# One 32-row TensorE tile for each head in three self-attention stages, and filler matmuls where TensorE waits

## The chip, the core and the metric

The kernel runs on one core of a Trainium2 chip. A core has five engines that run side by side and wait for each other through semaphores: TensorE (PE; its weight loads are listed apart as PEld), VectorE (DVE), ScalarE (ACT), GpSimd (POOL) and SyncE (SP), whose queue issues most DMAs. TensorE writes only into PSUM, which has eight banks of 128 x 512 floats. The metric is the device time of one execution in microseconds (us); lower is better.

## The reference

A decoder of four layers over `x` of 2 x 512 tokens x 128 features, with a context of 77 tokens for each batch element. Each layer is self-attention, cross-attention (in layer 0 a memory and convolution step) and a feed-forward part (experts with a router in layers 0 and 2, a ternary matrix in layer 1, a gated mixture in layer 3), each followed by residual and layer norm. The change is about the self-attentions of layers 0, 2 and 3, which have 16 heads of depth 8:

```python
def _L3_attn_ref(x, w_qkv, b_qkv, w_fc, b_fc):
    ...
    qkv = x @ w_qkv + b_qkv                      # 2 x 512 x 384, 16 heads of 8 features
    q, k, v = ...
    q = _rope(q); k = _rope(k)
    scores = jnp.einsum('bhtd,bhsd->bhts', q, k) / jnp.sqrt(jnp.float32(D))
    attn = jax.nn.softmax(scores, axis=-1)       # layer 2: causal mask first
    out = jnp.einsum('bhts,bhsd->bhtd', attn, v)
    out = jnp.transpose(out, (0, 2, 1, 3)).reshape(Bs, Ts, C)
    return out @ w_fc + b_fc
```

## The kernel before, in words

The program is a row of stages, each an `nc.Block` that all engines enter and leave together. Each engine has its own queue, written out by hand in this order; nothing is reordered by a planner. A layer is: `norm_stage` (L365), `project_stage` (L512), `attention_stage` (L963) or `wide_stage` (layer 1, L597, not changed), `norm_stage`, `cross_stage` (L1252), `norm_stage`, then `route_stage` (L1491) and `expert_stage` (L1659), `ternary_stage` (L1899) or `gated_stage` (L1793), and `norm_stage`. Here the stages between the large ones (norms, routes, projections) are called chains: one engine hands a small result to the next, and TensorE does a few matmuls or transposes and waits.

**Precision.** Queries and keys are kept as a sum of two fp32r parts, hi and lo, so that a score is q_hi k_hi + q_lo k_hi + q_hi k_lo. These three products stand under each other in the contraction.

**`attention_stage` before.** A unit is a batch element and a group of four heads (32 features): eight units. For a unit the queries stand once as 96 rows (three parts of 32 features, tile `QM`) and the keys four times (tile `KS`), once for each head, with the other heads' features put to zero. ACT (`build_first`, L1206 and L1207) copies the queries and builds the first head's keys, POOL (L1039) the other three. In a unit each head j and each of four blocks of 128 tokens gives one maxima matmul (L1056, 96 rows, 512 keys into banks 0 to 2), whose row maximum DVE takes (L1153); DVE splits the maxima in hi and lo (L1161, L1162), TensorE transposes them (L1075), ACT writes them into 8 more rows of `QM` (L1198). Then 16 score matmuls (L1087, 128 rows, banks 3 to 5) give scores less the maximum, ACT takes the exponential (L1217) into `probs`, and after each four of them TensorE multiplies by the values (L1102: four heads in four 32-column tiles of the array, each plain fp32 and so two instructions, bank 6). ACT copies the result (L1224), TensorE turns it (L1112), DVE divides by the sum (L1173 to L1177). The maxima of unit u+1 run between the scores of unit u; the first unit's 16 maxima run before all scores. In the causal stage (layer 2) products shrink to the keys that can be seen, and after each maxima and each score matmul a bf16 matmul of 128 columns over the whole array (`identb`, L1059 and L1090) adds the mask to the same bank.

The matmul's tile of the array follows from its operands: 96 or 128 rows take the whole array, and `b2` in `expert_stage` (L1720, 16 rows) takes a 32-row tile.

**Constants.** `marked_rows` (L281) writes the rows of `KS` that meet the maxima, on DVE in the first stage and in `ternary_stage` (behind it there `gate_spread`, L290), on POOL in layer 3's `project_stage`.

## Time and profile before

| what | value |
|---|---|
| three runs | 1936.77, 1938.4, 1951.3 us; median 1938.4 |
| profiled execution: span of the program's instructions | 1932.0 us |
| its own time | not listed apart from the span; the median run is 6.4 us above it |
| busy, share of the span: PE, PEld, DVE, ACT, POOL | 79%, 51%, 64%, 47%, 28% |
| mean granted TensorE clock | 0.857 of 2.4 GHz |
| attention stages of layers 0, 2, 3 (first to last instruction) | 40.7 to 184.9, 1055.3 to 1181.8, 1665.8 to 1808.4 us |

The profile has the hardware's record of one execution. A row of a timeline gives start in us, length in us, engine, line, operation, tiles out<-in, the matmul's rows*columns of the stationary operand and the moving operand's partitions x elements; "x8" is eight such instructions in a row, and what stands in brackets is idle time before it and what ended it. The starts of matmuls are recorded, their ends are modelled, so the pace of TensorE is read from start to start. A granted clock of 1.0 is 2.4 GHz and 0.5 is 1.2 GHz.

### The profile page before, as it was taken

To read this page: it belongs to the slowest core of one execution; us is meant where nothing else is said; L and a number is where in the kernel's file an instruction comes from. 1 tells how busy PE (TensorE), PEld (TensorE's weight loads), DVE (VectorE), ACT (ScalarE), POOL (GpSimd) and SP (SyncE) were. 2 spreads that over 40 slices of the span, in tenths; PEclk is the share of its full clock that TensorE was granted. 3 is DMA by queue.
4 is the path that set the end of the run, shared out by engine and by line. 5 is a ranking of instruction groups with operands and counts; after the bars stand their busy time and mean duration, and the time that the engine had idled before them with its cause. 6 is when DMAs were issued, how large, how long until landed. Compare 5 with 4: busy or idle time off the path is not lost. (4 is left out here: it accounts for less than half of the span.)

```text
span 1932.0 us, 20771 instructions
## 1 busy us (share of the span) xinstructions
PE 1533.5 (79%) x6779; PEld 981.2 (51%) x6779; DVE 1240.5 (64%) x2558; ACT 909.6 (47%) x1617; POOL 541.3 (28%) x410
## 2 busy tenths in 40 slices
PE   3887599986988888887954997978696967699767
PEld 2443477762444444456842554766474755344433
DVE  4664699983677777745555554746676967666344
ACT  2665477772333333332322563435565756266422
POOL 2221233310233333322222231314243422422110
PEclk8899599995999999997756897968887978699769
DMA  6000111101222232200012000002010100200000
GB/s 199 17 1 1 66 35 43 34 1 39 60 67 67 67 72 67 67 20 4 1 44 49 17 1 7 1 4 73 11 44 12 33 1 1 66 1 1 1 1 11
DMA packets 28560, 63.09 MB, mean 33 GB/s; under 512 B 6667, under 2 KB 9125, under 8 KB 27941
## 3 DMA queue, kind: packets, MB, share of 16 engines
q1 hardware_dynamic: 28021, 60.59, 11.6%
q10 hardware_dynamic: 432, 1.18, 0.3%
q8 instruction: 55, 0.90, 0.2%
q14 instruction: 52, 0.43, 0.1%
HBM read 26.62 MB, written 0.52 MB: 14 GB/s over the span
## 5 line engine op out<-in xcount | busy, mean ns | idle before, releaser
L1153 DVE TENSOR_REDUCE neg_max<-bank 128x1 f32<-128x512 f32 (+3 forms) x384 | 215.5, 617 | 142.7 <-PE bank L1056 89.8
L1217 ACT ACTIVATE probs<-bank 128x512 f32<-128x512 f32 (+3 forms) x384 | 192.4, 544 | 116.4 <-PE bank L1087 76.0
L1730 PE MATMUL bank<-operands,KS 128*128 128x512 f32 x768 | 224.5, 402 | 12.7 <-DVE operands L1770 12.6
L1770 DVE TENSOR_TENSOR operands<-att_feat,operands 128x512 fp32r<-128x512 f32 x256 | 223.8, 874 | 0.4
L1780 DVE TENSOR_TENSOR att_feat<-att_feat,bank 128x512 f32<-128x512 f32 x256 | 175.3, 685 | 50.5 <-ACT att_feat L1754 40.6
L1713 PE MATMUL bank<-QM,KS 128*128 128x512 f32 x512 | 206.6, 407 | 0.0
L1056 PE MATMUL bank<-KS,QM 96*128 96x512 f32 (+3 forms) x384 | 161.9, 472 | 43.4 <-ACT KS L1207 36.4
L1039 POOL TENSOR_SCALAR KS<-att_feat,consts 96x512 fp32r<-96x512 f32 x72 | 111.3, 1560 | 295.8 <-PE bank L1087 152.1
L1730 PEld LDWEIGHTS bank<-operands,KS 128*128 128x128 f32 x768 | 140.4, 188 | 57.7 <-DVE operands L1770 29.0
L1087 PE MATMUL bank<-QM,KS 128*128 128x512 f32 (+3 forms) x384 | 148.0, 419 | 24.3 <-ACT QM L1198 22.1
L1742 ACT CAST operands<-att_feat 128x512 fp32r<-128x512 f32 x256 | 156.8, 612 | 9.4 <-DVE att_feat L1780 9.4
L1056 PEld LDWEIGHTS bank<-KS,QM 96*128 96x128 f32 x384 | 77.9, 209 | 130.0 <-DVE neg_max L1153 68.2
L1754 ACT ACTIVATE att_feat<-bank,bias_buf 128x512 f32<-128x512 f32 x128 | 88.1, 688 | 71.4 <-PE bank L1713 67.9
L797 ACT ACTIVATE probs<-bank 128x512 f32<-128x512 f32 x128 | 76.1, 598 | 96.2 <-PE bank L715 94.9
L1713 PEld LDWEIGHTS bank<-QM,KS 128*128 128x128 f32 x512 | 100.7, 197 | 27.8 <-issue 3.0
L1754 ACT ACTIVATE att_feat<-bank,cols 128x512 f32<-128x512 f32 x128 | 88.2, 689 | 41.0 <-PE bank L1713 41.0
L1713 PE MATMUL bank<-x_lo,KS 128*128 128x512 f32 x256 | 104.2, 407 | 0.0
L864 DVE TENSOR_REDUCE neg_max<-bank 128x1 f32<-128x512 f32 x128 | 81.2, 664 | 31.7 <-PE bank L697 31.5
L1087 PEld LDWEIGHTS bank<-QM,KS 128*128 128x128 f32 x384 | 72.4, 197 | 57.5 <-ACT QM L1198 29.7
L944 POOL TENSOR_TENSOR v_aug<-v_aug,probs 128x1024 f32<-128x1024 f32 x32 | 75.4, 2357 | 81.3 <-ACT probs L797 81.0
L1102 PE MATMUL bank<-probs,v_aug 128*32 128x512 f32 (+3 forms) x768 | 92.1, 551 | 3.7 <-ACT probs L1217 3.7
L944 POOL TENSOR_TENSOR v_aug<-probs 128x1024 f32<-128x1024 f32 x16 | 37.8, 2365 | 188.3 <-ACT probs L797 188.3
(299 smaller groups left out, 2878.5 us busy)
## 6 DMA issues: line engine op xcount, KB each, us to landing
probs<-in_experts SPq DMA_DIRECT2D x32, 512.0 KB, 3.4
KS<-operands SPq DMA_DIRECT2D x96, 128.0 KB, 2.4
att_feat<-operands SPq DMA_DIRECT2D x63, 128.0 KB, 2.9
sel<-operands SPq DMA_DIRECT2D x48, 128.0 KB, 2.4
QM<-operands SPq DMA_DIRECT2D x24, 128.0 KB, 2.4
gate_parts<-operands SPq DMA_DIRECT2D x24, 128.0 KB, 2.4
weights<-in_weights SPq DMA_DIRECT2D x1, 2560.0 KB, 16.4
weights<-in_weights SPq DMA_DIRECT2D x1, 1992.0 KB, 8.1
```

The source lines that it names most:

```text
L944: pool.tensor_tensor(sum_buf[:, slot(u), :, :], exps[:, 0, :, :] if kt == 1 else sum_buf[:, slot(u), :, :], exps[:, kt, :, :], ALU.add).th ...
L1039: pool.tensor_scalar(KS[0:96, s, j, :], k_base(g)[0:96, tok], K("stack")[0:96, j:j + 1], None, ALU.mult).then_inc(*built.up())
L1056: ins = pe.matmul(bank[:, MX_BANKS[n % NX], 0:keys], query_op(u, j)[kr, q * P:(q + 1) * P], key_op(u, j)[kr, 0:keys], start=True, stop=True)
L1087: ins = pe.matmul(st[:, lo:S], key_op(u, j)[:, kt * P:(kt + 1) * P], query_op(u, j)[:, lo:S], start=True, stop=True)
L1153: ins = dve.tensor_reduce(o, bank[:, MX_BANKS[n % NX], 0:keys], X_AXIS, ALU.max, negate=True)
L1217: act.activation(probs[:, kt % 2, j, lo:S], bank[:, ST_BANKS[m % NS], lo:S], ACT.Exp, scale=scale).then_inc(*exp_done.up())
L1713: ins = pe.matmul(bank[:, i % 3, :], weight_part(n, w)[:, fs], halves(x, hf), start=(at == 0), stop=(at == 2))
L1730: ins = pe.matmul(bank[:, 6 + hf, :], weight_part(n, w)[:, fs], h_part[:, m % 4, x, :].bitcast(F32R), start=False, stop=(n == first + expe ...
L1742: act.copy(h_part[:, i % 4, 0, :].bitcast(F32R), h_buf[:, i % 3, :]).then_inc(*hi_ok.up())
L1754: act.activation(g_buf[:, i % 3, :], bank[:, i % 3, :], ACT.Gelu, bias=bias).then_inc(*gelu_done.up())
L1770: dve.tensor_tensor(h_part[:, i % 4, 1, :].bitcast(F32R), h_buf[:, i % 3, :], h_part[:, i % 4, 0, :], ALU.subtract).then_inc(*lo_ok.up())
L1780: ins = dve.tensor_tensor(h_buf[:, i % 3, :], g_buf[:, i % 3, :], bank[:, 4 + k % 2, :], ALU.mult)
```

## The change

In the three self-attentions each head gets its own 32 rows, partitions 32j to 32j+31: 8 features, and for each feature the three parts and one free row. The query tile (`x_lo`) has zeros in the free rows and `KS` ones; all three parts are laid out by strided DMAs from `parts`, all on SP's queue. The matmuls for maxima and scores read 32 rows (`row_group(j)`). The negative maxima (hi and lo) go into two columns a head of `max_cols`, are transposed with 128 columns, and DVE adds them to the queries from PSUM (`join_maxima`), which writes the free rows of `QM`. The builds on POOL and ACT are gone, as are the constant rows. Maxima now run 20 steps ahead of the scores (`LEAD`), through all units, and the head of a maxima matmul is (j + 2) mod 4 beside score head j.

`keep_clock(pe, n, to)` issues n bf16 matmuls of 128 x 128 by 512 columns over the whole array into a PSUM bank nobody reads. They stand in front of waits of TensorE in the norm, route, cross, memory and ternary stages, 24 at the start of an attention, two behind each of the first 20 maxima matmuls, later one ahead of each fourth (causal: each second) maxima matmul, and one behind each of the last 19 score matmuls. `project_stage` gains three memsets on POOL, 5,632 elements a partition.

```diff
-    max_parts = sb("max_parts", [P, QT, 8], F32R)
...
-            pool.memset(KS[:, :, :, :].bitcast(F32), 0.0)
-            pool.memset(QM[:, :, :].bitcast(F32), 0.0)
...
-            dve.wait_ge(*init_done.at(1))
-            marked_rows(dve)
...
+    warm_stream = K("l1_cos").bitcast(BF16).rearrange("p (n two) -> p n two", two=2)[:, :, 1]
+
+    def keep_clock(pe, n, to):
+
+        for _ in range(n):
+            pe.matmul(bank[:, to, :], identb[:, :], warm_stream, start=True, stop=True, skip_group_check=True)
...
+                        keep_clock(pe, 7, 7)
                         pe.wait_ge(*x_done.at(hf + 1))
                         for q in range(QT):
                             ins = pe.transpose(bank[:, 2 + hf, q * P:(q + 1) * P], x_tok[:, hf * QT + q, :], ident)
                         ins.then_inc(*xt_done.up())
+                    keep_clock(pe, 3 if hat is None else 0, 7)
                 for hf in range(2 if hat is not None else 0):
+                    keep_clock(pe, 8, 7)
...
-            if restore:
-                @block.gpsimd
-                def _(pool):
-                    pool.memset(QM[96:128, :, :].bitcast(F32), 0.0)
-                    marked_rows(pool)
+            @block.gpsimd
+            def _(pool):
+                pool.memset(x_lo[:, :].bitcast(F32), 0.0)
+                pool.memset(max_cols, 0.0)
+                pool.memset(KS[:, :, :, :].bitcast(F32), 1.0)
...
+        NG = QT * NJ
+        MX_BANKS, ST_BANKS, PVB, MISC = (0, 1, 2), (3, 4, 5), 6, 7
         NX, NS = len(MX_BANKS), len(ST_BANKS)
-        NG = QT * NJ
-        PVB, MISC = 6, 7
-        LEAD = 4
-        LAST = NG - LEAD
-        TURN = LAST + 3
-        START = 1
-        COPY, RESULT, FLUSH = 2, 5, 9
-
-        def maxima_of(n):
-
-            a, w = n - START, LAST - START
-            return range(a * NG // w, (a + 1) * NG // w) if 0 <= a < w else range(0)
-
-        (mx_done, mx_used, mp_done, mt_done, m_ready, st_done, exp_done, pv_done, o_ready, ot_done, on_done,
-         fl_done, fl_used, built, first_built) = (signals(n) for n in (
-             "mx_done", "mx_used", "mp_done", "mt_done", "m_ready", "st_done", "exp_done", "pv_done", "o_ready",
-             "ot_done", "on_done", "fl_done", "fl_used", "built", "first_built"))
-
-        GROUPS_AT_ONCE = 3
-        base_loaded = [signals(f"base_loaded{i}") for i in range(GROUPS_AT_ONCE)]
+        LEAD = NG + 4
+        TURN, JOIN = 13, 14
+        VALUES, COPY, RESULT, FLUSH = 2, 3, 6, 9
+        Q_STACK, K_STACK = ("q_hi", "q_lo", "q_hi"), ("k_hi", "k_hi", "k_lo")
...
+        def q_base(u):
+            return x_lo[:, (u % 2) * HF:(u % 2 + 1) * HF]
+
+        def q_full(u):
             return QM[:, u % 2, :]
 
-        def q_base(g):
-            return att_feat[:, 1 + g % GROUPS_AT_ONCE, :]
-
-        def k_base(g):
-            return att_feat[:, 1 + GROUPS_AT_ONCE + g % GROUPS_AT_ONCE, :]
-
-        Q_STACK, K_STACK = ("q_hi", "q_lo", "q_hi"), ("k_hi", "k_hi", "k_lo")
-
-        def load_base(eng, g, base, names):
-            for blk, name in enumerate(names):
-                eng.dma_start(base[32 * blk:32 * blk + 32, :], parts[name][32 * g:32 * g + 32, :].bitcast(F32)
-                              ).then_inc(*base_loaded[g % GROUPS_AT_ONCE].up(16))
-
-        def flush_of(u):
-            return units[u][1] == 3
+        def keys_of(g):
+            return KS[:, g // 2, 2 * (g % 2):2 * (g % 2) + 2, :].rearrange("p a n -> p (a n)")
+
+        def keys(u):
+            return keys_of(units[u][1])[:, tokens(u)]
+
+        def row_group(j):
+            return slice(32 * j, 32 * j + 32)
+
+        def max_tile(n):
+            u, i = divmod(n, NG)
+            q, j = divmod(i, NJ)
+            return u, q, (j + 2) % NJ
...
+                def load_queries(u):
+                    g = units[u][1]
                     if u >= 2:
-                        pool.wait_ge(*st_done.at((u - 1) * NG))
-                    for j in range(1, 4):
-                        pool.tensor_scalar(KS[0:96, s, j, :], k_base(g)[0:96, tok], K("stack")[0:96, j:j + 1],
-                                           None, ALU.mult).then_inc(*built.up())
+                        sp.wait_ge(*q_joined.at(u - 1))
+                    for c, name in enumerate(Q_STACK):
+                        sp.dma_start(q_base(u)[c:P:4, :].bitcast(F32),
+                                     parts[name][32 * g:32 * g + 32, tokens(u)].bitcast(F32)
+                                     ).then_inc(*q_loaded[u % 2].up(16))
+
+                def load_keys(g):
+                    for c, name in enumerate(K_STACK):
+                        sp.dma_start(keys_of(g)[c:P:4, :].bitcast(F32),
+                                     parts[name][32 * g:32 * g + 32, :].bitcast(F32)
+                                     ).then_inc(*k_loaded[g].up(16))
+
+                load_queries(0)
+                load_keys(0)
+                load_queries(1)
+                for g in range(1, 4):
+                    load_keys(g)
+                for u in range(2, NU):
+                    load_queries(u)
...
+                def max_step(n):
+                    u, q, j = max_tile(n)
+                    if n % NG == 0:
+                        pe.wait_ge(*q_loaded[u % 2].at(48 * (u // 2 + 1)))
+                        if u < 4:
+                            pe.wait_ge(*k_loaded[u].at(48))
                     if n >= NX:
                         pe.wait_ge(*mx_used.at(n - NX + 1))
-                    keys = (q + 1) * P if causal else S
-                    kr = slice(0, 96)
-                    ins = pe.matmul(bank[:, MX_BANKS[n % NX], 0:keys], query_op(u, j)[kr, q * P:(q + 1) * P],
-                                    key_op(u, j)[kr, 0:keys], start=True, stop=True)
+                    if n >= LEAD and n % (2 if causal else 4) == 0:
+                        keep_clock(pe, 1, MX_BANKS[n % NX])
+                    r, n_keys = row_group(j), (q + 1) * P if causal else S
+                    ins = pe.matmul(bank[:, MX_BANKS[n % NX], 0:n_keys], q_base(u)[r, q * P:(q + 1) * P],
+                                    keys(u)[r, 0:n_keys], start=True, stop=True)
                     if causal:
...
                 def turn_maxima(u):
                     pe.wait_ge(*mp_done.at(u + 1))
-                    misc_free(pe, u - 1)
+                    if u >= 2:
+                        pe.wait_ge(*on_done.at(u - 1))
+                    if u >= 5:
+                        pe.wait_ge(*fl_used.at(1))
                     for q in range(QT):
-                        ins = pe.transpose(bank[0:8, MISC, q * P:(q + 1) * P], max_parts[:, q, :].bitcast(F32), ident)
+                        ins = pe.transpose(bank[:, MISC, q * P:(q + 1) * P], max_cols[:, q, :], ident)
...
-                        pe.wait_ge(*m_ready.at(u + 1))
+                        pe.wait_ge(*q_joined.at(u + 1))
...
+                    ins = pe.matmul(st[:, lo:S], keys(u)[r, kt * P:(kt + 1) * P], q_full(u)[r, lo:S], start=True,
+                                    stop=True)
...
+                keep_clock(pe, 24, PVB)
+                for n in range(LEAD):
+                    max_step(n)
+                    keep_clock(pe, 2, PVB)
+                    if n == NG - 1:
+                        keep_clock(pe, 3, PVB)
+                        turn_maxima(0)
+                keep_clock(pe, 5, PVB)
                 for u in range(NU):
                     for n in range(NG):
                         scores(u, n)
-                        if n % NJ == 1 and u * QT + n // NJ >= 1:
+                        if u * NG + n + LEAD < NU * NG:
+                            max_step(u * NG + n + LEAD)
+                        elif u * NG + n + LEAD == NU * NG:
+                            pe.wait_ge(*mx_used.at(NU * NG))
+                        else:
+                            keep_clock(pe, 1, MX_BANKS[0])
+                        if n % NJ == VALUES and u * QT + n // NJ >= 1:
                             values(*divmod(u * QT + n // NJ - 1, QT))
-                        if u + 1 < NU:
-                            for i in maxima_of(n):
-                                max_step(u + 1, i)
                         if n == RESULT and u >= 1:
                             turn_result(u - 1)
-                        if n == FLUSH and u >= 1 and flush_of(u - 1):
-                            flush(u - 1)
+                        if n == FLUSH and u == 4:
...
+                def join_maxima(u):
+                    dve.wait_ge(*mt_done.at(u + 1))
+                    if u >= 2:
+                        dve.wait_ge(*st_done.at((u - 1) * NG))
+                    dve.tensor_tensor(q_full(u), q_base(u).bitcast(F32), bank[:, MISC, :], ALU.add
+                                      ).then_inc(*q_joined.up())
...
+                for n in range(LEAD):
+                    reduce_step(n)
+                    if n == NG - 1:
+                        split_maxima(0)
+                join_maxima(0)
                 for u in range(NU):
                     for n in range(NG):
-                        if u + 1 < NU:
-                            for i in maxima_of(n):
-                                reduce_step(u + 1, i)
+                        if u * NG + n + LEAD < NU * NG:
+                            reduce_step(u * NG + n + LEAD)
                         if n == RESULT and u >= 1:
                             normalise(u - 1)
-                        if n == LAST - 1 and u + 1 < NU:
+                        if n == NG + NG - LEAD - 1 and u + 1 < NU:
                             split_maxima(u + 1)
+                        if n == JOIN and u + 1 < NU:
+                            join_maxima(u + 1)
...
-                def maxima_rows(u):
-                    act.wait_ge(*mt_done.at(u + 1))
-                    act.copy(QM[96:104, u % 2, :], bank[0:8, MISC, :]).then_inc(*m_ready.up())
-
-                def build_first(u):
-                    b, g = units[u]
-                    s, tok = u % 2, slice(b * S, (b + 1) * S)
-                    act.wait_ge(*base_loaded[g % GROUPS_AT_ONCE].at(96 * (g // GROUPS_AT_ONCE + 1)))
-                    if u >= 2:
-                        act.wait_ge(*st_done.at((u - 1) * NG))
-                    act.copy(QM[0:96, s, :], q_base(g)[0:96, tok]).then_inc(*first_built.up())
-                    act.activation(KS[0:96, s, 0, :], k_base(g)[0:96, tok], ACT.Copy, scale=K("stack")[0:96, 0:1]
-                                   ).then_inc(*first_built.up())
...
+                keep_clock(pe, 12, 0)
...
+                    keep_clock(pe, 6, 7)
...
+                keep_clock(pe, 16, 7)
                 pe.wait_ge(*g_done.at(1))
                 for t in range(NT):
                     ins = pe.transpose(bank[0:16, 4 + t // QT, (t % QT) * P:(t % QT + 1) * P], gates[:, t, :], ident)
                 ins.then_inc(*gt_done.up())
+                keep_clock(pe, 14, 7)
...
+                keep_clock(pe, 8, 7)
...
-                constant_rows(dve)
+                gate_spread(dve)
 
             @block.tensor
             def _(pe):
+                keep_clock(pe, 16, 7)
                 pe.wait_ge(*wt_in.at(1))
                 pe.transpose(bank[:, 0, 0:P], tern_f[:, :], ident).then_inc(*wt_done.up())
                 for hf in range(2):
+                    keep_clock(pe, 12 if hf == 0 else 2, 7)
...
```

## Rows read from the trace of the kernel before

**Rows 1.** Windows by stage: us from and to, length, busy (count) by engine, clock, DMA.

```profile
54.60:167.00 112.40, 101.03 (x492) 47.06 (x492) 75.28 (x144) 75.39 (x139) 27.84 (x18) 0.98 0.03 8
446.60:485.00 38.40, 27.18 (x42) 10.16 (x42) 12.21 (x18) 5.72 (x10) 4.11 (x8) 0.50 0.25 59
878.90:986.30 107.40, 96.62 (x466) 83.95 (x466) 53.27 (x71) 29.85 (x53) 25.90 (x18) 0.67 0.01 2
1193.90:1283.60 89.70, 78.88 (x466) 66.94 (x466) 53.67 (x71) 29.55 (x53) 25.96 (x18) 0.82 0.02 4
1400.60:1462.60 62.00, 59.62 (x236) 44.63 (x236) 49.10 (x68) 39.81 (x66) 26.78 (x20) 0.90 0.11 35
1487.60:1545.70 58.10, 55.63 (x236) 42.58 (x236) 49.10 (x68) 39.82 (x66) 26.79 (x20) 0.96 0.12 37
```

**Rows 2.** Timeline of PE, layer 0 attention: first maxima, first scores, last unit's scores.

```profile
42.00 9.54 PE L1056 MATMUL bank<-KS,QM 96*128 96x512 f32 x16 [11.20 <-ACT KS L1207]
...
54.64 1.22 PE L1087 MATMUL bank<-QM,KS 128*128 128x512 f32 x2 [0.66 <-ACT QM L1198]
...
167.48 0.73 PE L1087 MATMUL bank<-QM,KS 128*128 128x512 f32 x2 [1.10 <-ACT QM L1198]
```

**Rows 3.** Timelines of PE, then DVE, near 104 us, layer 0 attention.

```profile
103.55 1.06 PE L1102 MATMUL bank<-probs,v_aug 128*32 128x512 f32 x8
104.55 0.50 PE L1056 MATMUL bank<-KS,QM 96*128 96x512 f32 x1
104.88 0.40 PE L1087 MATMUL bank<-QM,KS 128*128 128x512 f32 x1
...
105.08 3.08 DVE L1153 TENSOR_REDUCE neg_max<-bank 128x1 f32<-128x512 f32 x5 [4.21 <-PE bank L1056]
```

**Rows 4.** The page, costliest groups: busy, mean ns of one, idle before, releaser.

```profile
L1780 DVE TENSOR_TENSOR att_feat<-att_feat,bank 128x512 f32<-128x512 f32 x256 | 175.3, 685 | 50.5 <-ACT att_feat L1754 40.6
```

**Rows 5.** Waits from 1068 to 1167 us, causal stage: total us, times, longest.

```profile
DVE neg_max L1153 <- PE bank L1059: 41.7, 35, 3.7
```

**Rows 6.** Timeline of PE, causal stage: unit's first score, two maxima, next unit's first.

```profile
1083.23 0.49 PE L1087 MATMUL bank<-QM,KS 128*128 128x512 f32 x1 [0.66 <-ACT QM L1198]
...
1085.67 0.42 PE L1056 MATMUL bank<-KS,QM 96*128 96x384 f32 x1
...
1085.97 0.47 PE L1056 MATMUL bank<-KS,QM 96*128 96x512 f32 x1
...
1097.11 0.50 PE L1087 MATMUL bank<-QM,KS 128*128 128x512 f32 x1 [0.66 <-ACT QM L1198]
```

**Rows 7.** Timeline of PE, experts of layer 2: a 16-row matmul among 128-row ones.

```profile
1574.16 0.39 PE L1713 MATMUL bank<-x_lo,KS 128*128 128x512 f32 x1
1574.39 0.39 PE L1713 MATMUL bank<-QM,KS 128*128 128x512 f32 x1
1574.70 1.98 PE L1720 MATMUL bank<-q_feat,weights 16*128 16x512 f32 x4
1576.61 0.50 PE L1713 MATMUL bank<-QM,KS 128*128 128x512 f32 x1
1576.95 0.39 PE L1713 MATMUL bank<-x_lo,KS 128*128 128x512 f32 x1
```

**Rows 8.** Timeline of PE, gated stage: plain fp32 matmuls of 512 columns, whole array.

```profile
1884.86 1.02 PE L1815 MATMUL bank<-x_feat,weights 128*128 128x512 f32 x2
1885.71 1.02 PE L1816 MATMUL bank<-x_feat,weights 128*128 128x512 f32 x2
```

**Rows 9.** Timelines of PE and DVE in chain stages: a norm, two of a router, constant rows.

```profile
1182.24 3.75 PE L405 MATMUL bank<-weights,att_feat 128*128 128x128 f32 x16 [1.08 <-PEq L1019]
...
1557.43 3.55 PE L1526 MATMUL bank<-weights,x_feat 128*128 128x4 f32 x16 [1.06 <-PEq L381]
1565.33 1.88 PE L1531 MATMUL bank<-consts,gates 128*16 128x128 f32 x8 [4.36 <-DVE gate_sum L1578]
...
1011.82 3.31 DVE L284 TENSOR_SCALAR KS<-o_sums,consts 32x512 fp32r<-32x512 f32 x8
```

145 lines of the change are left out of this document (43 added, 102 removed).

## The prediction

> **What bounds the kernel now.** I read the windows by stage first, then the timelines inside the stages that the change touches. TensorE is the engine to watch in all large stages: in the experts it is busy 59.62 of 62.0 us, in the first attention, once scores run, 101.03 of 112.4, while DVE and ACT have 75 each [rows 1]. Clock matters where it is low: the two cross stages run the same work in 107.4 and 89.7 us at mean clocks of 0.67 and 0.82, two expert stages in 62.0 and 58.1 us at 0.90 and 0.96 [rows 1]. A clock of 0.67 means that (1 - 0.67) x 2 x 107.4 = 71 us were at the low level (1.2 GHz); the other stage has 32 us. So 39 us of low clock cost 17.7, or 0.46 us each; for the experts it is (12.4 - 4.6) us for 3.9, or 0.5.
>
> The attentions differ. In layer 0 the scores start at 54.64, the last of eight units at 167.48: 112.84 / 7 = 16.1 us a unit [rows 2]. A score or maxima matmul takes 0.24 us of TensorE, a group of value matmuls 1.0 (103.55 to 104.55) [rows 3], so a unit has 32 x 0.24 + 4 x 1.0 = 11.7 us of these; DVE has 16 maxima at (3.08 - 0.68) / 4 = 0.60 us from start to start (0.68 being the length of one, by 75.28 us for mostly 108 of them, [rows 1, 3]), 9.6 us. No engine is full: the rest goes into turns, where scores wait for the maxima rows and for the 1.1 us of [rows 2]. The causal unit takes 1097.11 - 1083.23 = 13.88 us, and there TensorE leaves almost no gap but 0.66 us [rows 6], while DVE waits for it 41.7 us over seven units [rows 5]. So causal attention is bound by TensorE's queue, the others by turns.
>
> **The price that decides: changing the tile.** A matmul of 32 rows stands in another tile than `identb` (fillers, mask), the transposes and the values. The trace has the same change at the 16-row matmul of the experts [rows 7]: it starts 0.31 us after its predecessor (usual 0.23), four plain fp32 ones take 1.91 us up to the next (4 x 0.43 = 1.72 by [rows 8], as (1885.71 - 1884.86) / 2), and the first full one after it holds 0.34 in place of 0.23. One visit there and back costs 0.08 + 0.19 + 0.11 = 0.38 us. The mask is bf16, whose weights may load faster, and part of a pair's present time is its own weight load; so I take 0.30 to 0.38 for a visit between 32-row and full matmuls; the low end of the range is 0 (short matmuls of other types need not behave like the row), the high end 0.45. I take 0.30 for the causal pair, 0.36 elsewhere, since the 16-row tile is the nearest row.
>
> The Trainium skill, "TensorEngine Tiling (Array Packing)", Key Properties, speaks against this change: going to another tiling mode, not merely to another tile, drains TensorE. It gives no time; taken at the row's 0.38 for all visits it makes the causal sum below 0.08 x 32 x 8 = 20 us dearer.
>
> **Causal attention (layer 2).** Before, maxima of 384 and mask take 1085.97 - 1085.67 = 0.30 us, and over 128 to 512 columns the mean is about 0.27 [rows 6]; 32 pairs make 8.7 us. After, each pair is a visit: 0.27 + 0.30 = 0.57, x 32 = 18.2. (A filler, bf16 of 512 columns, is in no row; one pass of the two that plain fp32 makes in 0.43 is 0.22.) Values with their own visits stay 3.5 (13.88 - 8.7 - 0.66 - two turns of 0.5), transposes 0.9, 8 fillers x 0.22 = 1.7. A unit is 24.3 us for 13.9. POOL's and ACT's builds go, but they hid behind TensorE. The front: 20 maxima, each 0.57 + 2 x 0.22 = 1.0, make 20, plus 2.2 for eight fillers and a turn, from 1056.6 + 0.9: first score at 1079.7 (was 1068.6). Then 108 of 128 score steps, 6.75 units, 164; the last 20 steps 0.79 each, 15.7, and 4.4 for values, 4 for the last result. End at 1268 where it was 1181.8: **+87 us**. Between visits of 0.2 and 0.45 it is +60 to +125; at 0 it is about +10, since fillers are added to a full queue.
>
> **Plain attentions (layers 0 and 3).** First the load: SP alone issues six DMAs where SP and ACT had three each, but no build follows, so I leave the first matmul at 42.4 (was 42.0, [rows 2]). In the front each maxima stands between pairs of fillers: 0.24 + 0.36 + 0.43 = 1.03 us, above DVE's 0.60, so 20 take 20.6, and 3.1 for fillers and turn: first score at 66.1 (was 54.64), with four more maxima done. In the steady part, four steps hold 8 matmuls of 32 rows, a filler (0.22 + 0.36) and values (1.0 + 0.2). Neighbours in different row tiles and banks can overlap; the four value matmuls of [rows 3], in column tiles, do so, as eight take 1.0 us, where eight plain fp32 of 512 columns one after another would take 3.4 by [rows 8]. I count the eight as 1.0 in place of 1.9. That is 2.8 us, x 4 = 11.2, and 1.4 for transposes. DVE has 9.6 + 0.69 for the join ([rows 4]; a new step of the same form) + 1.1 for split and division: 11.4. Neither hides all of the other; I take 13.5 a unit. 6.75 x 13.5 = 91, end of steady part at 157. The last 20 steps each carry a filler and its visit: 0.24 + 0.58 = 0.82, 16.3 in all, + 5.3 values + 4.5 end: 183.3 against 184.9. So **-1.6 each, -3 for both**: what the maxima gain in the middle goes into front and tail. The same with fully serial matmuls: a unit is 4 x (1.9 + 0.58 + 1.2) + 1.4 = 16.1, with waits 17, so +22 each. The Trainium skill, "TensorE: Matmul & The Clock Gate", Measured speedup vs the span model, gives 3.07 for four row tiles of 512 columns; by it the eight would be 0.6 us and the unit DVE's 11.4 plus waits, 12.5, an estimate of 7 us less a stage. No row of 32-row tiles at once exists here.
>
> **Chains.** Fillers keep the clock at the high level, as long as it works. Terms:
> - Norms (17): half of 3.75 us stands ahead of DVE's first half, and drops from 1.9 to 0.95 as the clock doubles; the last four transposes, 0.9 to 1.1 us by the router's eight of 1.88, lose about 0.45 [rows 9]. Some norms are warm already or have no product: -1.1 each, and fillers that outlast a wait give 0.3 back: -14.
> - Routers (6): 3.55 becomes 1.8, and 1.88 becomes 1.06 [rows 9]: -2.5. Sixteen fillers are 3.5 us inside a wait of 4.36 [rows 9]: covered, at the high clock only (6.8 at the low one). -14.
> - Experts: 28 us of low clock in five stages by the windows, at 0.5 us: -14 [rows 1].
> - Cross: the first to the speed of the second, 17.7, and little in the others: -20 [rows 1]. Nothing holds the clock inside, so 0 to -40.
> - `wide_stage`: 38.4 us at 0.50 with 27.18 busy [rows 1] could lose 13; nothing fills its waits, so -7. Projections, three, -2 each; gated and memory -2.
> - Constant rows: 3.31 us off the end of the ternary stage [rows 9], and 1 off the first. `project_stage`'s memsets are 5,632 elements on POOL, hidden behind TensorE's and DVE's 11 us at least.
>
> Sum: -14 - 14 - 14 - 20 - 7 - 6 - 2 - 4 = **-81**, bounds -35 and -115.
>
> **Total.** 87 - 3 - 81 = +3 on the profiled span of 1932.0. The page gives no other time of that execution; the median run is 6.4 us above the span, and I add them: 1932 + 3 + 6.4 = 1941; I say 1943 as the clock will not hold in every chain. This case alone: 1905 to 1985.
>
> **Rivals.**
> 1. *Changing tiles is cheap* when both sides are fp32r or bf16, the row's price being one of plain fp32. For: only plain fp32 stands on the visit's side in [rows 7]. Against: the matmuls before and after it there are fp32r and pay too. Then the causal stage gives +10, the plain ones: front 12.5 + 1.5 us, units 12.3, tail 17, end at 156, -28 each; total 10 - 56 - 81 = -127, **1811**; with weaker chains 1835.
> 2. *Slower: row tiles don't overlap*, in `scores` next to `max_step`. The pair's two weight loads and matmuls then stand in line, +22 in each plain attention: 1943 + 47 = **1990**. It decides from a unit of 14.5 us on. For: no fp32r matmuls overlap anywhere here. Against: the values do.
> 3. *The fillers don't hold the clock.* Then the 81 are not gained, and sixteen fillers of 0.43 outlast the 4.36 by 2.5: 6 x 5 + 17 = +47. 1938 + 84 + 47 = **2069**. Against: in the experts the clock holds with waits between matmuls.
>
> **Chances.** Forecast 0.46, rival 1 0.27, rival 2 0.20, rival 3 0.05, else 0.02. One per cent, 19 us, is about what a measurement of this kernel can tell from no change. Faster by more: all of rival 1 and a fifth of the forecast, 0.36. Slower by more: rivals 2 and 3 and a third of the forecast, 0.42. Within: 0.22. Range: from rival 1's 1811 to beyond rival 2's 1990, 1808 to 2005; the likeliest case alone has 1905 to 1985.
>
> **What would show it.** Causal stage: starts from a 32-row matmul to its mask and on; a pair at 0.55 or more confirms the price, below 0.35 refutes it; the stage's length 190 to 230 us. Plain stages: starts of score and maxima neighbours 10 ns apart or 0.24; first score near 66. Chains: routers' 16 matmuls at 1.8 us, granted clock near 1 from norm to norm. The prediction is wrong if the causal stage is under 150 us, or if the clock stays low in routes and norms.

## The result: slower by 4.9%

The kernel after takes 2040.53 us (median of 4 runs, 2036.41 to 2044.31), the kernel before, run beside it, 1939.11 (1936.77 to 1951.3): a ratio of 1.0492, 95% interval 1.0444 to 1.0539. The profiled span is 2040.4 us against 1932.0, so +108.4. The forecast was 1943 and the range ended at 2005. The prediction was wrong. Executions of one kernel differ by the clock that they are granted: the four of run 1 below take 2014.16 to 2075.6 us with mean clocks of 0.803 to 0.772.

The page after, costliest groups (line, engine, operation, operands, count | busy, mean ns of one | idle before and what ended it), and its row of the granted clock in 40 slices:

```profile
PEclk9799999988999999966885555787899999899979
...
L1140 DVE TENSOR_REDUCE neg_max<-bank 128x1 f32<-128x512 f32 (+3 forms) x384 | 228.0, 621 | 220.1 <-PE bank L1046 170.2
L1199 ACT ACTIVATE probs<-bank 128x512 f32<-128x512 f32 (+3 forms) x384 | 196.2, 547 | 359.9 <-PE bank L1072 218.8
L351 PE MATMUL bank<-consts,identb 128*128 128x512 bf16 x897 | 276.7, 426 | 18.6 <-PEq L516 15.0
```

The two engines that read the scores wait 170 and 219 us for the two **mask** matmuls (L1046, L1072). Those stand only in the causal attention, and there the clock row has its fives. Windows of after (from and to, length, busy (count) of PE, PEld, DVE, ACT, POOL, clock, DMA share, GB/s), the first in layer 0, the others inside the causal stage:

```profile
54.60:167.00 112.40, 105.72 (x566) 38.37 (x575) 82.85 (x155) 68.28 (x128) 0.00 (x0) 0.91 0.04 11
1043.00:1067.50 24.50, 24.19 (x104) 9.61 (x103) 10.85 (x25) 1.79 (x3) 0.00 (x0) 1.00 0.16 43
1067.50:1111.90 44.40, 43.69 (x137) 18.00 (x138) 11.36 (x24) 9.54 (x21) 0.00 (x0) 0.50 0.02 5
1149.40:1214.30 64.90, 63.55 (x208) 27.07 (x210) 17.11 (x40) 13.69 (x31) 0.00 (x0) 0.50 0.03 7
1296.00:1315.00 19.00, 17.08 (x105) 7.12 (x103) 1.10 (x4) 8.29 (x20) 0.00 (x0) 1.00 0.00 1
```

The clock is full in the front, where pairs of fillers stand between the products, falls at 1067.5, soon after the first scores (1063.81), stays at 0.50 but for four short stretches, and comes back in the tail, at 1296.2. TensorE was **busy 43.69 of 44.40 us** while it was low: no wait let it fall.

Length of each kind of stage, from its first instruction to the next stage's, with the microseconds at the low clock in brackets:

| stage | before | after | change | predicted |
|---|---|---|---|---|
| causal attention | 126.9 (21) | 273.4 (215) | +146.5 | +87 |
| attention, layer 0 | 144.5 (18) | 142.8 (21) | -1.7 | -1.6 |
| attention, layer 3 | 142.9 (18) | 134.3 (0) | -8.6 | -1.6 |
| norms | 204.2 | 199.4 | -4.8 | -14 |
| routers | 87.6 | 80.9 | -6.7 | -14 |
| experts | 435.8 | 429.7 | -6.1 | -14 |
| cross | 218.0 | 220.8 | +2.8 | -20 |
| wide | 410.2 | 406.8 | -3.4 | -7 |
| projections | 68.6 | 67.0 | -1.6 | -6 |
| gated, memory | 58.7 | 56.6 | -2.1 | -2 |
| ternary, first block | 33.7 | 28.0 | -5.7 | -4 |

So +136 from the attentions and -28 from all the rest, where +84 and -81 were predicted. Nearly all of the error lies in two terms: the causal stage is 60 us too cheap in the sum, and the fillers' gain is 53 us too large.

Single matmuls: the causal stage of before (three rows, from a product to the next one with a mask between), then after: layer 0 (four), the causal stage at the high clock (four), and at the low one (three); start, length, line, tile, shape:

```profile
1084.70 0.47 PE L1087 MATMUL bank<-QM,KS 128*128 128x512 f32 x1
...
1085.06 0.36 PE L1056 MATMUL bank<-KS,QM 96*128 96x256 f32 x1
...
1085.30 0.48 PE L1087 MATMUL bank<-QM,KS 128*128 128x512 f32 x1
```

```profile
100.55 0.50 PE L1069 MATMUL bank<-QM,KS 32*128 32x512 f32 x1
100.55 0.49 PE L1043 MATMUL bank<-KS,x_lo 32*128 32x512 f32 x1
100.55 0.49 PE L1069 MATMUL bank<-QM,KS 32*128 32x512 f32 x1
100.98 0.40 PE L351 MATMUL bank<-consts,identb 128*128 128x512 bf16 x1
...
1065.10 0.50 PE L1069 MATMUL bank<-QM,KS 32*128 32x512 f32 x1
1065.53 0.23 PE L1072 MATMUL bank<-causal_st,identb 128*128 128x128 bf16 x1
1065.68 0.38 PE L1043 MATMUL bank<-KS,x_lo 32*128 32x256 f32 x1
1066.00 0.23 PE L1046 MATMUL bank<-causal_s,identb 128*128 128x128 bf16 x1
...
1239.89 0.68 PE L1043 MATMUL bank<-KS,x_lo 32*128 32x384 f32 x1
1240.50 0.29 PE L1046 MATMUL bank<-causal_s,identb 128*128 128x128 bf16 x1
1240.72 0.68 PE L1069 MATMUL bank<-QM,KS 32*128 32x384 f32 x1
```

The reader is to see three things. Products of different row tiles start together (100.55 three times, and the next filler 0.43 us later): the tiles overlap. At the high clock a 512-column product and its mask hold the array 1065.68 - 1065.10 = 0.58 us and a 256-column one 1066.16 - 1065.68 = 0.48 (the next product starts at 1066.16); in the trace of before such pairs take 1085.06 - 1084.70 = 0.36 and 1085.30 - 1085.06 = 0.24. The visit costs **0.22 to 0.24 us**. At the low clock a pair with 384 columns takes 1240.72 - 1239.89 = 0.83, where before took 0.30 [rows 6]: 2.8 times as much. That is twice 0.30 and 0.23 more: by this row the pair's own work doubles and the visit costs the same at either clock.

Unit times, from one join of the maxima (the DVE step between two units) to the next: 13.9 us in the causal stage before, 30.3 to 35.2 after, 35.2 in a stretch wholly at the low clock. In layer 0 it was 16.1 and is 13.1, but for two units of 15.5 and 17.2 in which the clock fell.

### The profile page after: what moved, and what is told of

The parts are those of the page before. It is cut to its first block and busy times, and to the rows that moved or that the text cites. A ratio compares the mean times of both kernels' runs of the same rounds, so it can differ in the third digit from the quotient of the medians.

```text
span 2040.4 us, 22449 instructions
## 1 busy us (share of the span) xinstructions
PE 1804.5 (88%) x7676; PEld 1036.3 (51%) x7742; DVE 1263.3 (62%) x2566; ACT 872.6 (43%) x1545; POOL 428.0 (21%) x333
## 5 line engine op out<-in xcount | busy, mean ns | idle before, releaser
L1140 DVE TENSOR_REDUCE neg_max<-bank 128x1 f32<-128x512 f32 (+3 forms) x384 | 228.0, 621 | 220.1 <-PE bank L1046 170.2
L351 PE MATMUL bank<-consts,identb 128*128 128x512 bf16 x897 | 276.7, 426 | 18.6 <-PEq L516 15.0
L1043 PE MATMUL bank<-KS,x_lo 32*128 32x512 f32 (+3 forms) x384 | 170.3, 531 | 11.2 <-issue 6.3
L1069 PE MATMUL bank<-QM,KS 32*128 32x512 f32 (+3 forms) x384 | 176.6, 529 | 3.1 <-DVE neg_max L1140 1.8
L351 PEld LDWEIGHTS bank<-consts,identb 128*128 128x128 bf16 x963 | 94.6, 103 | 139.1 <-issue 78.2
L1069 PEld LDWEIGHTS bank<-QM,KS 32*128 32x128 f32 x384 | 72.4, 211 | 101.7 <-ACT probs L1199 46.9
L1083 PE MATMUL bank<-probs,v_aug 128*32 128x512 f32 (+3 forms) x768 | 111.2, 658 | 0.9 <-ACT probs L1199 0.7
L1688 PEld LDWEIGHTS bank<-QM,KS 128*128 128x128 f32 x512 | 97.7, 191 | 26.8 <-ACT att_feat L1729 3.0
L1043 PEld LDWEIGHTS bank<-KS,x_lo 32*128 32x128 f32 x384 | 70.1, 210 | 75.4 <-issue 63.4
L856 DVE TENSOR_REDUCE neg_max<-bank 128x1 f32<-128x512 f32 x128 | 81.3, 665 | 31.0 <-PE bank L689 30.8
L936 POOL TENSOR_TENSOR v_aug<-v_aug,probs 128x1024 f32<-128x1024 f32 x32 | 75.5, 2358 | 81.2 <-ACT probs L789 80.9
```

The costliest lines, as they stand in the source:

```text
L351: pe.matmul(bank[:, to, :], identb[:, :], warm_stream, start=True, stop=True, skip_group_check=True)
L1043: ins = pe.matmul(bank[:, MX_BANKS[n % NX], 0:n_keys], q_base(u)[r, q * P:(q + 1) * P], keys(u)[r, 0:n_keys], start=True, stop=True)
L1069: ins = pe.matmul(st[:, lo:S], keys(u)[r, kt * P:(kt + 1) * P], q_full(u)[r, lo:S], start=True, stop=True)
L1083: ins = pe.matmul(bank[32 * j:32 * j + 32, PVB, lo:S], v_aug[:, b * QT + kt, 4 * g + j, :], probs[:, kt % 2, j, lo:S], start=(kt == 0), st ...
L1140: dve.tensor_reduce(neg_max[:, u % 2, q, j:j + 1], bank[:, MX_BANKS[n % NX], 0:n_keys], X_AXIS, ALU.max, negate=True).then_inc(*mx_used.up())
L1688: ins = pe.matmul(bank[:, i % 3, :], weight_part(n, w)[:, fs], halves(x, hf), start=(at == 0), stop=(at == 2))
```

## The experiments

The theory behind the runs (A in most of the texts below): the causal stage pays twice, a visit of 0.23 us for each mask, and a clock that this stream of visits brings down although TensorE is never idle. The last part holds only in part, as run 5 shows. The rivals (B): the fillers are the load; or the visits are dearer in a full stream and the clock is a bystander; or fillers in the chains bring nothing.

**1. No filler at all.** `for _ in range(n)` in `keep_clock` becomes `range(0)`.

> The changed kernel with no filler matmul anywhere. If the 146 us that causal attention lost come from changing tiles alone (0.23 us a visit from the changed kernel's trace, 32 x 8 visits = 59 us at the high clock) and from a clock that falls because of these changes, the causal stage stays near 250 us (the 64 + 16 fillers' own time is 15 to 35 us less) and the total is 1939 + 120 to 135 - 5 = 2054 to 2070 with the chains back at their old lengths, or lower if fillers cost the plain attentions more than they give: there the front of 20 maxima goes at DVE's 0.60 us and the first score comes about 10 us earlier, the tail loses 8 us, so 125 us a plain stage, total about 2010. If the fillers are what costs the causal stage, it is under 180 us here.

Measured: 2014.16, 2055.15, 2071.3 and 2075.6 us, before beside it 1940.02; the profile is that of 2055.15. Its causal stage takes 255.8 us with 246 at the low clock. So the fillers do not make the loss: without them the stage is still 129 us longer than before, and the shortest of the four runs is 74 us over before. Against the kernel after (2036.41 to 2044.31) one run is shorter and three are longer, so these runs do not say what the fillers are worth in total. The chains go back to their times of before. The clock falls in the plain stages too, and costs time there: in layer 3 (85 us low, 142.9 us for 134.3) the units that are wholly low take 15.5 and 19.3 us where the later ones take 12.6. Layer 0 has 60 us low and still takes 135.5, as long as run 7 has it at the high clock, because its front without fillers is shorter: the first score comes 16.0 us after the stage's start instead of 22.1.

**2. The fillers of the chains alone.** The kernel before with the `keep_clock` calls of norms, routers, cross, memory, projection and ternary stages, and nothing else.

> The kernel before with the fillers of the norm, route, cross, memory and ternary stages only; attentions as before. By the stage ledger of the two traces the chains and the large stages behind them gave 28 us, of them about 6 from the dropped constant rows and builds, which stay here: expected 1939 - 22 = 1917. If the gain of the chains in the changed kernel came from elsewhere (shifted clock windows), this is 1939 within 6 us.

Measured: 1895.49 us (1886.13 to 1907.93), ratio 0.9774, interval 0.9712 to 0.9835. The fillers are the good half of the change: -44 us by the medians, -26 by the profiled execution (1906.1 against 1932.0), whose ledger is: experts -12.7, projections -6.4, norms -3.7, routers -2.8, gated -1.9, cross -1.4, wide -0.4, attentions +3.6. It gave more than the 22 us that the text expects.

**3. Row tiles in layers 0 and 3 only**, with those fillers; the causal attention in its old form.

> Fillers in the chains, 32-row tiles and their fillers in the two plain attentions, causal attention with whole-array operands as before. If causal attention is the whole loss, this is 2040.5 - 146.5 = 1894, plus about 3 for the constant rows that the causal stage needs again: 1897. If part of the loss sits elsewhere (SBUF traffic, DMA queue, plain attentions), it stays above 1920.

Measured: 1910.53 us (1906.79 to 1923.3), ratio 0.9843 (0.9809 to 0.9878). It lies between the two values of its text, 1897 and 1920: the causal stage is nearly all of the loss, and there is no gain over run 2. Layer 3 is shorter by 9.7 us, but layer 0 had 38 us at the low clock and took 150.0, and the second cross attention fell into the long form of the first (107.7 us with 65 low, where it has 88.9 with 26).

**4. The masks behind both products.** Score product, maxima product, then both masks:

```diff
+                    if causal and held:
+                        held.pop()()        # the mask of the scores, kept back
                     if causal:
                         ins = pe.matmul(... identb[:, :], causal_s[:, :], ...)
```

> The changed kernel, in causal attention with the score and maxima products of a step next to each other and then both mask matmuls: half of the visits, and products in different row tiles side by side. Theory A: at the high clock a step costs 0.6 us in place of 1.0, the unit 16 to 18 us, and the stage 150 to 175 us if the clock holds with half of the changes; at 0.5 it would be near 230. Theory B: the clock stays at 0.5 in most of the stage and it is 200 us or more.

Measured: 2015.22 us in one run, before beside it 1947.27; causal stage 242.0 us, 188 of them low, units 25 to 30 us. 31 us less than after, with fewer visits and 27 us less at the low clock; the clock fell all the same. The stage is over the 200 us that the text names for B, and near the 230 that it gives A at the low clock, so it does not decide between them.

**5. The mask in the head's own rows**, so that no mask is a visit (three quarters of each mask are left out). The filler of each second step, the transposes and the values still change the tile.

```diff
-   ... identb[:, :], causal_s[:, :], start=False
+   ... identb[r, :], causal_s[r, :], start=False
```

> The changed kernel, but the causal mask matmul reads only the 32 rows of its head's tile, so it adds a quarter of the mask (another result) and there is no change of tile between a product and its mask. Theory A (changing tiles empties the array, costs 0.23 us a visit and lets the clock fall): the clock stays at 1.0 through most of causal attention and the stage falls from 273 to 115 to 140 us. Theory B (32-row matmuls are too little work for the clock, whatever stands between them): the clock is 0.5 in most of the stage as before, and the stage is 150 us or more.

Measured: 1975.28 us in one run; causal stage 188.6 us with 126 at the low clock. The outcome is that of the text's B (low in most of the stage, 150 us or more), not A's 115 to 140 at the high clock: **the clock falls here without the masks' visits**, so they are not needed for its fall. The first unit, at the high clock, takes 13.6 us; first units are the short ones (29.1 for 30.6 in run 7, 19.7 for 20.7 in run 9), so it is no shorter than the 13.9 of before. The others take 15.7 to 22.6. Of the 85 us less than after, visits and 89 us less of low clock are not told apart here.

**6. The visits without the rest.** The kernel before, where only the mask's matmul uses 32 rows of `identb` (the rest of each mask is left out): products of 96 and 128 rows, no filler.

> The kernel before, with products over 96 and 128 rows of the array as they were, but the causal mask matmul reads 32 rows (a quarter of the mask, another result), so that each pair of product and mask is a visit to another tile while the products stay large. Theory A (tile changes cost 0.23 us a visit and bring the clock down): the pair goes from 0.27 to 0.50 us, the unit from 13.9 to about 21 us at the high clock and the stage from 126.5 to 185 us, or with a clock at 0.5 to 250 or more. Theory B (the clock falls because 32-row products are little work): the price is paid, the clock stays near 1.0, the stage is 170 to 190 us.

Measured: 2078.12 us in one run, and its window over six units of the causal stage:

```profile
1108.00:1301.00 193.00, 189.60 (x624) 85.48 (x624) 52.15 (x120) 54.44 (x120) 26.48 (x18) 0.50 0.00 1
```

TensorE is busy 98% of it and the clock is 0.50 throughout; a unit takes 32.3 us for 13.9. A 32-row mask at each product is enough, without row tiles for heads, joins, or fillers. With run 5: the masks' visits can bring the clock down, and it can fall without them.

**7. Three fillers ahead of every maxima product** of the causal stage (`n % 1`, `keep_clock(pe, 3, ...)`).

> The changed kernel, in causal attention with three fillers ahead of each maxima product in the steady part where it has one ahead of each second. If fillers can hold the clock there, it is 1.0 and a unit costs 32 x 0.50 + 48 x 0.22 + 4.5 = 31 us, the stage about 265 us, hardly other than the 273 at the low clock. If not, at 0.5 the unit is some 60 us and the stage over 400.

**8. One filler ahead of every one** (`keep_clock(pe, 1, ...)`, no modulo).

> The kernel after with one filler ahead of every steady maxima product of the causal attention instead of every second (108 products; some 54 fillers more than the kernel after has there). With three ahead of each the clock stayed high and a unit took 30.5 us. Theory A (visits cost about 0.23 us each at the high clock and the rest of the loss is the clock): if one filler a step holds the clock, a unit is 30.5 - 2 x 16 x 0.227 = 23.2 us, the stage 250 - 73 x 1 to 2 = about 195 to 205 us, the kernel about 1970 us; if it does not hold it, a unit is 28 to 35 us as in the kernel after, the clock row shows half, and the kernel stays at 2015 to 2045 us. Theory B (the visits themselves cost more than 0.23 us in a full stream, the clock is a bystander): a unit stays above 28 us although the clock row shows 1.0.

Measured: 2017.19 and 2082.36 us in one run each. The causal stages of run 7 and run 8 by window, and a unit of each between two joins:

```profile
1041.20:1291.50 250.30, 247.65 (x1232) 103.86 (x1231) 75.14 (x168) 60.91 (x138) 0.00 (x0) 1.00 0.04 9
...
1120.86 0.68 DVE L1155 TENSOR_TENSOR QM<-x_lo,bank 128x512 fp32r<-128x512 f32 x1
1151.43 0.68 DVE L1155 TENSOR_TENSOR QM<-x_lo,bank 128x512 fp32r<-128x512 f32 x1
```

```profile
1055.10:1358.50 303.40, 295.27 (x998) 116.52 (x1015) 75.13 (x168) 61.08 (x138) 0.00 (x0) 0.57 0.03 7
...
1183.63 0.68 DVE L1155 TENSOR_TENSOR QM<-x_lo,bank 128x512 fp32r<-128x512 f32 x1
1222.22 0.68 DVE L1155 TENSOR_TENSOR QM<-x_lo,bank 128x512 fp32r<-128x512 f32 x1
```

**This pair sizes the clock.** The kernel with 216 more fillers (three instead of one ahead of 108 products) is 53 us shorter in this stage: 30.6 us a unit at clock 1.0 against 38.6 at the low one. (Some records of matmuls are missing from the traces; the second count of a row, the weight loads, is complete: 1231 - 1015 = 216.) Run 7 is as its text has it if the fillers hold the clock. Run 8's unit is 3.4 us longer than the 35.2 of after, and 8 more fillers at twice 0.22 are just that. Taking run 7's extra 40 fillers a unit off at 0.227 us each (their pace from start to start there), TensorE being busy 247.65 of 250.30 us, after's unit would be 30.6 - 9.1 = 21.5 us at the high clock, for 35.2 at the low one. For the stage (two more ahead of 54 products, three ahead of the other 54: 270 extra fillers, 61 us): 250.7 - 61 = 189 us. So of +146.5 us some **62 are visits and fillers at the high clock, and 84 the clock**. Both are worked out from run 7, not measured in one run of their own. My expectation for run 8, that one filler a step might hold the clock, fell on its unfavourable side.

**9. Masks together, two fillers right behind them**: one visit a step. The maxima step's filler goes, and in `scores`, behind its wait:

```diff
+                    if causal:
+                        keep_clock(pe, 2, ST_BANKS[m % NS])
```

> The kernel after with, in the causal attention, a step's two products side by side and then its two masks, as in the run with the masks together, and two fillers right behind the masks in place of the one between the products: one visit to the heads' row tiles a step instead of two or three. With the masks together and the old place of the fillers a unit took 25 to 30 us, mostly at the low clock. Theory A: two fillers a step (0.45 us) and one visit of about 0.23 us a step: 16 x (2 x 0.25 columns' time for the two products, 0.1 for the masks, 0.45, 0.23) plus 3.5 us of values and transposes gives 20 to 22 us a unit at the high clock, the stage 175 to 190 us, the kernel about 1950 us, if the clock is held. Theory B (the clock is a bystander): the unit does not fall under 25 us, whatever the clock row shows. If the clock is not held, this run says nothing on B.

Measured: 1952.12 us in one run; the stage, a step, and a unit:

```profile
1030.80:1223.10 192.30, 188.19 (x1143) 73.87 (x1163) 74.55 (x168) 60.82 (x138) 0.00 (x0) 1.00 0.05 12
...
1119.85 0.22 PE L1050 MATMUL bank<-causal_s,identb 128*128 128x128 bf16 x1
1119.90 0.61 PE L351 MATMUL bank<-consts,identb 128*128 128x512 bf16 x2
1120.45 0.43 PE L1075 MATMUL bank<-QM,KS 32*128 32x384 f32 x1
1120.45 0.44 PE L1045 MATMUL bank<-KS,x_lo 32*128 32x384 f32 x1
1120.82 0.23 PE L1079 MATMUL bank<-causal_st,identb 128*128 128x128 bf16 x1
...
1111.81 0.68 DVE L1168 TENSOR_TENSOR QM<-x_lo,bank 128x512 fp32r<-128x512 f32 x1
1132.48 0.68 DVE L1168 TENSOR_TENSOR QM<-x_lo,bank 128x512 fp32r<-128x512 f32 x1
```

A unit takes 20.7 us at clock 1.0, inside the 20 to 22 expected; the stage, with 192.8, ended just above its 175 to 190. Both products start at 1120.45 and the first mask 0.37 us later. Half the visits and overlapping products take 9.9 us a unit off run 7, of which 16 fillers are 3.6. It is 80 us better than after in this stage, and still 66 worse than the form of before. Run 8 has one filler a step and is low, this run has two and half the visits and is not; which of the two holds the clock is not told apart.

**10. The visits of run 6, the clock held** by three fillers ahead of each causal maxima product (again only a part of each mask is added).

> The kernel before with its causal masks multiplied over 32 rows of the identity instead of 128 (the lower 96 rows of each mask are left out), as in the earlier run in which the stage took 266 us wholly at the low clock, and now with three fillers ahead of every maxima product, to hold the clock. Theory A: the stage is that of before (127) + 3 x 128 x 0.227 = 87 us of fillers + 256 visits of 0.23 = 59 us, less up to 11 us that TensorE was idle before: 262 to 273 us at the high clock, the kernel about 2075 to 2090. Theory B (in this layout the visit is dearer or cheaper than in the kernel after, so that the size of the loss is no property of the tile change alone): outside 240 to 290 us at the high clock. If the clock is low all the same the stage is over 300 us and it tells nothing on the price.

Measured: 2085.9 us in one run, stage 269.1 us, 64 of them low. The stage's total is inside 262 to 273, but for two reasons that offset each other: the fillers did not hold the clock throughout, and the visits came out cheaper over a unit. A unit at clock 1.0, and two products with their mask:

```profile
1125.80:1211.10 85.30, 82.38 (x433) 38.72 (x439) 25.55 (x58) 24.68 (x56) 11.76 (x8) 1.00 0.00 1
...
1149.61 0.57 ACT L1209 CAST QM<-bank 8x512 fp32r<-8x512 f32 x1 [0.26 <-PE bank L1086]
1179.35 0.57 ACT L1209 CAST QM<-bank 8x512 fp32r<-8x512 f32 x1 [0.26 <-PE bank L1086]
...
1150.24 0.50 PE L1098 MATMUL bank<-QM,KS 128*128 128x512 f32 x1 [0.66 <-ACT QM L1209]
1150.67 0.23 PE L1101 MATMUL bank<-causal_st,identb 32*128 32x128 bf16 x1
1150.83 0.50 PE L1098 MATMUL bank<-QM,KS 128*128 128x512 f32 x1
```

29.7 us: 13.9 of before (the gap of 0.66 us [rows 6] is still there), 48 fillers for 10.9, and 4.9 for 32 visits, which is 0.15 us each. A single pair has the full price: 1150.83 - 1150.24 = 0.59 for the 0.36 of before, 0.23 us as in the kernel after. So read on a pair the visit costs the same in this layout; why it comes to less over a unit with fillers is not shown. After's unit on the same count is (21.5 - 13.9 - 1.8 + 0.66) / 32 = 0.20 a visit, the gap being gone there. Without fillers run 10's unit would be 18.8 us at the high clock; run 6 had 32.3 at the low one. The clock's part, 13.5 us a unit, is that of after (35.2 - 21.5 = 13.7).

**11. A better combination.** The kernel before, with run 2's fillers (five fewer in the second half of norms that only add), row tiles in the last attention alone, and fillers where run 2 was still low:

```diff
+                        keep_clock(pe, 2, 2 * (i % 2))      # cross: scores, behind the wait for its bank
+                        keep_clock(pe, 3, PVB)              # wide: ahead of each piece of the first projections
+                keep_clock(pe, 24, PVB)                     # first two attentions, at the start; 2 behind each first maxima
```

> The kernel before with the fillers of the chains, the row tiles in the last attention alone (where they were 8.6 us shorter), and fillers where the clock was still low: two ahead of each scores step of the cross attentions, three ahead of each piece of the wide attention's first projections and some between its first maxima, 24 at the start of the first two self-attentions and two between their first maxima; five fewer in the norms that only add. Theory A (work of a stage at the low clock costs time wherever TensorE bounds it): the fillers alone gave 1895; minus 9 (last attention), minus 15 (the cross attention of layer 1: 107.6 us with 65 at the low clock, the other one 88.9), minus 8 (wide: 409.8), minus 5 (fronts), minus 2 (norms): about 1857, between 1845 and 1880. Theory B (fillers cost what they bring where TensorE is nearly full): the two cross attentions gain nothing in sum, and the kernel stays at 1880 to 1895.

Measured: **1865.74 us** (1863.88 to 1868.35), ratio 0.9618 (0.9595 to 0.964), better than both kernels. The first cross attention, in run 2 and here:

```profile
872.70:980.00 107.30, 96.81 (x478) 83.80 (x478) 53.28 (x71) 29.88 (x53) 25.92 (x18) 0.70 0.01 2
```

```profile
863.20:953.00 89.80, 80.61 (x499) 66.98 (x506) 53.09 (x71) 29.90 (x53) 25.94 (x18) 0.89 0.01 3
```

Twenty-eight more weight loads in the count, and 17.5 us less; the second cross attention, already near its short form, grew by 2.9 (88.9 to 91.8). Wide gained 10.1, the three attentions 13.2 (9.7 of it layer 3's tiles).

**12. Row tiles in the first attention as well**, on that combination.

> The last combination (fillers wider, row tiles in the last attention) with row tiles in the first self-attention as well. There the tiled form took 134 to 136 us where the clock row showed none or little of the low level ahead of it and 143 to 152 where it showed 20 to 42 us of it, against 144.5 for the old form. Theory A (the tiled form is shorter by some 9 us a plain attention, if the clock is high): with one filler in four steps as in the kernel after, 1866 - 9 = 1857 us if the clock holds, 1866 to 1873 if it falls for 20 to 40 us within the stage; I expect the first. Theory B (the tiled form has no gain of its own in this stage): 1866.

Measured: 1863.51 us (1859.82 to 1875.62), ratio 0.9602 (0.9543 to 0.9661): not to be told from run 11, where I expected 1857. Layer 0 took 151.6 us with 41 at the low clock, as in run 3; in runs 7, 8 or 9 the same code there had 0 to 42 us of it and took 135 to 152. With these fillers the tiled form is shorter by 9 us when the clock holds and longer by 7 when it doesn't, and one filler in four steps does not decide which.

## Why the prediction was wrong

**The causal sum: the visit right, the clock missing.** Its order was right (pairs of product and mask make it slower), and the part that it did price came out a little smaller: 0.22 to 0.24 us a visit for my 0.30, a unit of 21.5 us at the high clock for my 24.3, +62 us for my +87 (worked out from run 7). What failed is an assumption that stood in no sentence of that step: all its durations were taken at the high clock, since TensorE was busy there [rows 6]. The measured stage ran 215 of 273 us low, which added 84. My bounds of +60 to +125 came from the visit's price alone and so could not reach +146.5.

**Rival 3 named a clock that is not held and put it in the wrong place.** It had the fillers fail in the chains, for 2069 us; that this is near the measured 2040 is chance. In the chains they mostly hold the clock: norms went from 134 low microseconds to 39, routers from 88 to 25. They failed inside the causal attention, where I had argued from the experts that the clock holds with waits between matmuls. The waits are no guide: the experts have them and keep the clock, the causal stage has almost none and loses it. The trace of before showed this, in the first cross attention, where no matmul of the window reads fewer than 96 rows:

```profile
899.00:924.00 25.00, 25.00 (x96) 21.84 (x96) 10.63 (x15) 5.56 (x11) 4.15 (x4) 0.50 0.00 1
```

TensorE was busy all of 25 us at the low clock there. I had taken from the cross stages what low clock costs, and not that it can come with a full queue.

**Rivals 1 and 2.** Changing the tile is not cheap (0.22 to 0.24 us on single pairs, in after and in run 10). Row tiles do overlap: the starts at 100.55 refute rival 2. The Trainium skill, "TensorEngine Tiling (Array Packing)", Key Properties, has a drain at each change of mode: the trace agrees (0.23 us a visit here, and between the first units of run 5, 13.6 us with 12 fillers and no visit for a mask, and of run 7, 29.1 us with 49, 37 fillers of 0.227 leave 7.1 us for 32 masks, 0.22 each).

**The plain attentions.** Unit 13.1 us for my 13.5; the front was the miss: first score at 59.25, not 66.1. I let 20 maxima start at 42.4; they start at 37.16. Most of this is the chain ahead: TensorE ends its projections at 26.6 instead of 30.8 us. From there to the first maxima it is 10.5 us where it was 11.20 [rows 2]. ACT's build, which ended that wait, was little of it: in run 1, which has neither build nor fillers, TensorE still waits 9.46 us there, for the DMA of the keys. The 20 take 20.4 us, as counted (20.6), up to the fillers at 57.57. At the high clock the stage is 135.5 (run 7's layer 0), so -9 and not -1.6. In layer 0 of after 20 us of low clock, across the two long units, gave 7 of it back, and the total there looks as predicted by accident. Layer 3, never low, had -8.6.

**The chains: -28 where -81 was predicted.** Two routers of after on PE:

```profile
1433.14 1.92 PE L1499 MATMUL bank<-weights,x_feat 128*128 128x4 f32 x16 [1.06 <-PEq L370]
1435.14 5.15 PE L351 MATMUL bank<-consts,identb 128*128 128x512 bf16 x15
1440.13 1.03 PE L1505 MATMUL bank<-consts,gates 128*16 128x128 f32 x8
...
1681.06 2.80 PE L1499 MATMUL bank<-weights,x_feat 128*128 128x4 f32 x16 [1.06 <-PEq L370]
1684.10 5.72 PE L351 MATMUL bank<-consts,identb 128*128 128x512 bf16 x15 [0.24 <-issue]
1689.66 1.03 PE L1505 MATMUL bank<-consts,gates 128*16 128x128 f32 x8
```

In the first the matmuls match the prediction (1.9 and 1.0 us, for 3.55 and 1.88 before [rows 9]). In the second the clock fell at 1681.9, within the sixteen matmuls, which take 2.80. In both it was low under part of the sixteen fillers (15 recorded), which then take 5.15 and 5.72 us for the 3.5 of my sum and hold the transposes back, 0.5 and 1.5 us behind DVE's last step: the case for which I had reckoned 6.8. Such falls, 3.4 to 6.8 us in five of six routers, halve the routers' term. The norms' term of -14 came to -5 (there are 16 of them, not 17): those that only add got *longer*, 10.9 and 11.2 to 11.8, because seven fillers stand between their two halves, which started 1.0 us apart before and 2.0 after; with two there (run 11) they take 10.7. The largest miss is cross, -20 for +2.8: twelve fillers ahead of the loop do nothing for a loop in which the clock falls while TensorE is busy. Two inside each step brought it (run 11, 17.5 us). Wide is the same: -3.4 with none inside, -10 with some. The half microsecond per microsecond of low clock held: experts in run 2, 27 us fewer low, 12.7 shorter. What failed is that the fillers would end nearly all of it. The count of low microseconds went from 552 to 342 in run 2, and to 157 in run 11.

**Left open.** Why the clock falls in a stream in which TensorE is busy is not known. A 32-row mask beside each product is enough (run 6); it falls, for less of the stage, without the masks' visits (run 5), and in the cross attention with no 32-row matmul at all. Which property of these streams does it the runs don't separate. Nor is it settled why the same layer 0 code has 0 or 40 us of low clock in different kernels: runs 7 and 8 start that stage at 38.15 and 38.10 us and have 0 and 42.

## What to carry to other kernels

Price a change of tile by the visit (here 0.22 to 0.24 us on a single pair, 0.15 to 0.20 averaged over a unit) and count how many stand in a step; put all matmuls of one mode side by side, and keep 128-row masks out of a stream of 32-row products. Then ask what clock the new stream will have: every duration in a sum is a duration at one of two clocks, and an engine that is busy all the time can still be at half. Fillers belong inside the loops where the clock falls as well as in the waits ahead of them, and no more of them than a wait holds.

## What was not expected of the hardware

- The granted clock is low under a stream without idle time: 0.50 over 193 us with TensorE busy 189.60 (run 6), and over 25 us of 25.00 in a cross attention of before. The Trainium skill, "TensorE: Matmul & The Clock Gate", Part 1, says that activity releases the throttle. By these rows a TensorE that the profile shows as busy is not enough for that.
- Adding work can shorten: 216 more matmuls in a stage, 53 us less (run 7 against run 8).
- A visit does not double with the low clock: a pair of 384 columns takes 0.83 us there, twice its 0.30 of before and 0.23.
- Three fp32r products of 512 columns in different row tiles, with 32 rows each, leave for the next full matmul after 0.43 us (100.55 to 100.98), the same as one alone (1065.10 to 1065.53).
